# A graph layer on one core: 37 slots for blocks of x instead of 24, with refills spread out

## The diff under test

The tiles of the edge stage lie in two large tiles, edge_sb and work_sb, and a small spare_sb is new. Once the edge stage has ended they hold 7, 5 and 1 blocks of x, which makes 37 slots with the 24 over rows_io. SyncE loads 16 blocks over rows_io as before, then waits until the edge stage has ended, loads 13 blocks into the new slots, and goes on with 8 over rows_io. In the last stage the 61 refills are spread over 86 blocks, by a formula in the block's number, and each waits for a store that lies further back. The last store holds only the rows that no other store writes, and waits for none.

```diff
--- before.py
+++ after.py
@@ -47,7 +47,13 @@
 BLOCKS = -(-NODES // ROWS)
 HALVES = 2 * BLOCKS
 ASLOTS = 7
-XSLOTS = CHUNKS // 2
+XROWS = CHUNKS // 2
+XEDGE = 7
+XWORK = 5
+XSPARE = 1
+XSLOTS = XROWS + XEDGE + XWORK + XSPARE
+XFIRST = 16
+LATE = BLOCKS - XSLOTS
 LAG = 2
 RING = 4
 BACK = 3
@@ -77,9 +83,11 @@
 
         rows_io = sb("rows_io", [P, TILES * D])
         agg_in_sb = sb("agg_in_sb", [P, ASLOTS, BLOCK])
-        x_sb = rows_io[:, 0 : XSLOTS * BLOCK].rearrange("p (k f) -> p k f", k=XSLOTS)
-        feats = sb("feats", [P, CHUNKS, TPC * RBF])
-        src_all = sb("src_all", [P, GROUP, CHUNK], I32)
+        edge_sb = sb("edge_sb", [P, CHUNKS * TPC * RBF + GROUP * CHUNK])
+        feats = edge_sb[:, 0 : CHUNKS * TPC * RBF].rearrange("p (n k) -> p n k", n=CHUNKS)
+        src_all = edge_sb[:, CHUNKS * TPC * RBF :].bitcast(I32).rearrange("p (c i) -> p c i", c=GROUP)
+        work_sb = sb("work_sb", [P, XWORK * BLOCK + CHUNK])
+        spare_sb = sb("spare_sb", [P, XSPARE * BLOCK])
         dst_idx = sb("dst_idx", [P, TILES], I32)
         agg_idx = sb("agg_idx", [P, TILES], I32)
         src_cols = sb("src_cols", [P, 2, TILES])
@@ -102,19 +110,26 @@
         ln_a = sb("ln_a", [P, GT])
         ln_b = sb("ln_b", [P, GT])
         rsq = sb("rsq", [P, GT])
-        h = sb("h", [P, CHUNK])
-        hT = sb("hT", [P, CHUNK])
-        g = sb("g", [P, CHUNK])
         feat_in = sb("feat_in", [P, TPC * RBF])
         featT = sb("featT", [ONE + 1, P])
-        soft1 = sb("soft1", [P, CHUNK])
-        sumT = sb("sumT", [P, CHUNK])
-        act1 = sb("act1", [P, CHUNK])
-        msg = sb("msg", [P, CHUNK])
-
-        pairs = [sb(f"pairs{j}", [P, CHUNK - j * P]) for j in range(TPC)]
+        h, hT, g, soft1, sumT, act1, msg = (work_sb[:, k * CHUNK : (k + 1) * CHUNK] for k in range(7))
+
+        free = 7 * CHUNK
+        pairs, onward = [], [None]
+        for j in range(TPC):
+            pairs.append(work_sb[:, free : free + CHUNK - j * P])
+            free += CHUNK - j * P
+        for i in range(1, TPC):
+            onward.append(work_sb[:, free : free + i * P])
+            free += i * P
+        assert free <= XWORK * BLOCK + CHUNK
+
+        x_rows = [rows_io[:, k * BLOCK : (k + 1) * BLOCK] for k in range(XROWS)]
+        x_more = [spare_sb[:, k * BLOCK : (k + 1) * BLOCK] for k in range(XSPARE)]
+        x_more += [edge_sb[:, k * BLOCK : (k + 1) * BLOCK] for k in range(XEDGE)]
+        x_more += [work_sb[:, k * BLOCK : (k + 1) * BLOCK] for k in range(XWORK)]
+        x_sb = x_rows[0:XFIRST] + x_more + x_rows[XFIRST:]
         act2 = [sb(f"act2{k}", [P, CHUNK]) for k in range(RING)]
-        onward = [None] + [sb(f"onward{i}", [P, i * P])[:, :] for i in range(1, TPC)]
         ident = sb("ident", [P, P])
         ident_bf = sb("ident_bf", [P, P], BF16)
         ones_bf = sb("ones_bf", [P, P], BF16)
@@ -290,33 +305,43 @@
                     next_src(group * GROUP + c, c)
 
             def load_x(m, k):
-                sp.dma_start(x_sb[:, k, :], block_rows(x, m)).then_inc(x_in[k], 16)
+                sp.dma_start(x_sb[k], block_rows(x, m)).then_inc(x_in[k], 16)
 
             def load_agg(m, k):
                 sp.dma_start(agg_in_sb[:, k, :], block_rows(agg, m)).then_inc(agg_in[k], 16)
 
-            for m in range(XSLOTS):
-                sp.wait_ge(sum_ps, 2 * m + 3)
-                for j in range(TPC):
-                    sp.wait_ge(scattered[j], 16 * (2 * m + 2))
+            def load_x_over_rows(m, pair):
+                sp.wait_ge(sum_ps, 2 * pair + 3)
+                for j in range(TPC):
+                    sp.wait_ge(scattered[j], 16 * (2 * pair + 2))
                 load_x(m, m)
+
+            for m in range(XFIRST):
+                load_x_over_rows(m, m)
+            sp.wait_ge(feat_sb, CHUNKS)
+            sp.wait_ge(onward_sb, CHUNKS)
+            sp.wait_ge(sum_ps, CHUNKS)
+            for m in range(XFIRST, XFIRST + len(x_more)):
+                load_x(m, m)
+            for m in range(XFIRST + len(x_more), XSLOTS):
+                load_x_over_rows(m, m - len(x_more))
             sp.wait_ge(s_zero, 16 * (ZBLOCKS + 1))
             sp.wait_ge(agg_done, 1)
             for m in range(ASLOTS):
                 load_agg(m, m)
 
+            late = 0
             for m in range(BLOCKS):
                 if m + ASLOTS < BLOCKS:
                     sp.wait_ge(z2_ps, 2 * m + 2)
                     load_agg(m + ASLOTS, m % ASLOTS)
                 sp.wait_ge(added, 2 * m + 2)
-                if m == BLOCKS - 1:
-                    sp.wait_ge(stored[(m - 1) % XSLOTS], 16 * ((m - 1) // XSLOTS + 1))
-                sp.dma_start(block_rows(out, m), x_sb[:, m % XSLOTS, :]).then_inc(stored[m % XSLOTS], 16)
-                back = m - LAG
-                if back >= 0 and back + XSLOTS < BLOCKS:
-                    sp.wait_ge(stored[back % XSLOTS], 16 * (back // XSLOTS + 1))
-                    load_x(back + XSLOTS, back % XSLOTS)
+                new = (max(0, m * ROWS - (NODES - ROWS))) // RPP
+                sp.dma_start(block_rows(out, m)[new:P, :], x_sb[m % XSLOTS][new:P, :]).then_inc(stored[m % XSLOTS], 16)
+                while late < min(LATE, max(0, m - LAG) * LATE // (XSLOTS + LATE - 12)):
+                    sp.wait_ge(stored[late % XSLOTS], 16 * (late // XSLOTS + 1))
+                    load_x(late + XSLOTS, late % XSLOTS)
+                    late += 1
             for k in range(XSLOTS):
                 sp.wait_ge(stored[k], 16 * ((BLOCKS - 1 - k) // XSLOTS + 1))
 
@@ -363,7 +388,7 @@
 
             for m in range(BLOCKS):
                 gp.wait_ge(x_in[m % XSLOTS], 16 * (m // XSLOTS + 1))
-                rows = x_sb[:, m % XSLOTS, :].rearrange("p (r d) -> p r d", d=D)
+                rows = x_sb[m % XSLOTS].rearrange("p (r d) -> p r d", d=D)
                 gp.tensor_tensor(rows, rows, bo2_rows[:, :].rearrange("p (a d) -> p a d", a=1).to_broadcast([P, RPP, D]), ALU.add).then_inc(biased, 1)
 
 
@@ -828,7 +853,7 @@
                 if k == 0:
                     dve.wait_ge(biased, m + 1)
                 dve.wait_ge(o_ps, b + 1)
-                rows = x_sb[:, m % XSLOTS, k * CHUNK : (k + 1) * CHUNK]
+                rows = x_sb[m % XSLOTS][:, k * CHUNK : (k + 1) * CHUNK]
                 dve.tensor_tensor(rows, ps_o[b % RING][:, :], rows, ALU.add).then_inc(added, 1)
 
             for b in range(HALVES):
```

## The program it belongs to

```python
h = jnp.maximum(_layernorm(x, axis=-1), 0.0)      # x: 100000 x 128, f32
h = h @ W_in2f
Wij = ssp(edge_attr_20 @ W_f1 + b_f1) @ W_f2 + b_f2   # 25000 edges; ssp(t) = softplus(t) - log 2
Wij = Wij * edge_weight[:, None]
x_ij = h[dst] * Wij
agg = jax.ops.segment_sum(x_ij, src, num_segments=100000)
out = x + ssp(agg @ W_o1 + b_o1) @ W_o2 + b_o2
```

## Where the time went without the edit

| what | value |
|---|---|
| median of 3 runs | 974.56 us (973.08 to 975.88) |
| the profiled execution | 974.35 us, span 972.5 us |
| busy | PE 703.6, DVE 594.1, ACT 503.6, POOL 722.6 us |
| q1, the queues of the plain DMAs | 221.62 MB |
| last stage, first load of agg to the end | 619.73 to 972.5 us |

### Profiler output for the unedited kernel

The page is one execution under the profiler, slowest core; times in us unless marked ns, Lnnn a source line. Parts: engine busy times, 40 slices in busy tenths (PEclk is TensorE's granted clock), DMA queues, the critical chain, the costliest instruction groups (busy, mean ns, idle before and its releaser), DMA issues.

```text
span 972.5 us, 17507 instructions
## 1 busy us (share of the span) xinstructions
PE 703.6 (72%) x5338; PEld 631.0 (65%) x5338; DVE 594.1 (61%) x1929; ACT 503.6 (52%) x981; POOL 722.6 (74%) x502
## 2 busy tenths in 40 slices
PE   0078999599799899899993000397777777777797
PEld 0057888488688688688883000397777767677797
DVE  4267787387677577577662000196666666766697
ACT  0044555355455465455551000397676766667696
POOL 6777777777888888888788888899996566666600
PEclk9999999899899899899998555699999999999999
DMA  5987789977355454444974545699999999999996
GB/s 158 380 324 265 260 309 360 411 264 300 64 68 68 58 63 62 58 68 68 273 169 61 79 57 80 211 351 419 418 419 420 420 420 419 420 420 419 419 419 275
DMA packets 94321, 247.78 MB, mean 255 GB/s; under 512 B 12910, under 2 KB 40641, under 8 KB 88002
## 3 DMA queue, kind: packets, MB, share of 16 engines
q1 hardware_dynamic: 59778, 221.62, 58.2%
q0 software_dynamic: 34496, 25.72, 18.6%
HBM read 131.32 MB, written 115.97 MB: 254 GB/s over the span
## 4 chain that ended last, share of the span: by engine, by line
PE 28%; DMA 27%; POOL 23%; issue 12%; ACT 6%; DVE 3%; ACTq 1%; DVEq 0%; SPq 0%; POOLq 0%
DMA agg_in_sb<-agg 24%; POOL rows_io L344 14%; PE bank L490 9%; POOL agg L356 9%; PE bank L598 4%; PE bank L539 4%; PE bank L527 3%; PE bank L482 3%; ACT h L413 2%; PE ps_mask L490 2%; ACT soft L387 2%; DMA agg<-rows_io,agg_idx 1%; ACT sumT L391 1%; DMA out_dram<-rows_io 1%; PE bank L516 1%
## 5 line engine op out<-in xcount | busy, mean ns | idle before, releaser
L356 POOL DMA_INDIRECT agg<-rows_io,agg_idx x196 | 304.8, 1555 | 62.1 <-issue 56.1
L367 POOL TENSOR_TENSOR rows_io<-rows_io,bo_rows 128x1024 f32<-128x1024 f32 x98 | 229.4, 2364 | 76.7 <-DMA rows_io<-in_x_dram 74.8
L824 DVE SCALAR_TENSOR_TENSOR act<-act,bank 128x512 f32<-128x512 f32 x196 | 134.7, 687 | 197.0 <-ACT act L458 192.4
L598 PE MATMUL bank<-ident,agg_in_sb 128*128 128x128 f32 x784 | 122.6, 280 | 164.8 <-DMA agg_in_sb<-agg 164.8
L453 ACT ACTIVATE act<-bank,ln 128x512 f32<-128x512 f32 x196 | 134.9, 688 | 187.7 <-PE bank L598 184.2
L344 POOL DMA_INDIRECT rows_io<-in_x_dram,dst_idx x196 | 186.1, 949 | 61.8 <-issue 59.4
L598 PEld LDWEIGHTS bank<-ident,agg_in_sb 128*128 128x128 f32 x784 | 89.7, 143 | 178.8 <-issue 107.2
L490 PE MATMUL bank<-wo,act 128*128 128x128 f32 x1176 | 155.6, 275 | 1.0 <-DVE act L824 1.0
L490 PEld LDWEIGHTS bank<-wo,act 128*128 128x128 f32 x1176 | 142.9, 192 | 1.5 <-DVE act L824 1.0
L458 ACT ACTIVATE act<-act,half 128x512 f32<-128x512 f32 x196 | 139.5, 712 | 0.0
L516 PE MATMUL bank<-pairs,msg 128*128 128x512 f32 (+3 forms) x392 | 116.2, 440 | 0.4 <-DVE msg L777 0.4
(11 more groups left out here) (94 smaller groups left out, 970.2 us busy)
## 6 DMA issues: line engine op xcount, KB each, us to landing
agg<-agg_in_sb SPq DMA_DIRECT2D x49, 1024.0 KB
rows_io<-in_x_dram SPq DMA_DIRECT2D x98, 512.0 KB, 8.8
agg_in_sb<-agg SPq DMA_DIRECT2D x98, 512.0 KB, 9.7
out_dram<-rows_io SPq DMA_DIRECT2D x98, 512.0 KB, 10.3
src_all<-src_padded SPq DMA_DIRECT2D x49, 256.0 KB, 3.6
rows_io<-in_x_dram,dst_idx POOLq DMA_INDIRECT x196
agg<-rows_io,agg_idx POOLq DMA_INDIRECT x196, 3.3
agg<-agg_in_sb SPq DMA_DIRECT2D x1, 256.0 KB
```

Source lines behind the costliest of these rows:

```text
L356: gp.indirect_dma_start(agg[:, :], bass.IndirectOffsetOnAxis(agg_idx[:, t : t + 1], 0), rows_io[:, t * D : (t + 1) * D], None, compute_op= ...
L367: gp.tensor_tensor(rows, rows, bo2_rows[:, :].rearrange("p (a d) -> p a d", a=1).to_broadcast([P, RPP, D]), ALU.add).then_inc(biased, 1)
L598: tr = pe.transpose(ps_z2[u % RING][:, j * P : (j + 1) * P], agg_in_sb[:, slot, at : at + D], ident[:, :])
L824: dve.scalar_tensor_tensor(act2[k][:, :], act2[k][:, :], LOG_CAP, ps_z2[k][:, :], ALU.min, ALU.max).then_inc(act2_sb, 1)
```

## Expected

The prediction took the DMA engines to bound the last stage, at 419 GB/s. It summed -16.2 (bytes) - 4 (end) + 1.5 (adds) = -18.7 us, from 974.6 to 956.0 us, range 951.5 to 962.

## Timing with the edit

Change in run time: -1.6%.

The changed kernel takes 959.68 us (957.77 to 960.32) against 974.94 us (973.08 to 975.88) before, medians of four runs each: 15.3 us, or 1.6%, less. The ratio is 0.9843, 95% interval 0.9822 to 0.9863. The profiled execution spans 958.3 us, against 972.5 us.

The account below looks back on a forecast made before the run.

Parts of the forecast that it names:

- That DMA bounds the last stage: Last stage: DMA engines busy throughout from 820 to 860 us at 419 GB/s while PE, DVE and ACT each have idle time.
- 4 us at the end of the kernel: End of last stage: refills spread to within ten blocks of the end give 3 us back, the last store 1 us more.
- The last store: End of the kernel: the last store no longer waits for its neighbour, 1 us less.
- The adds: 1.5 us forecast: Scatter adds before the last stage: a burst of 13 more x loads costs their chain on POOL 1.5 us.
- The rival that did not come: Scatter adds: the burst holds them up for its whole length, 17 us, giving 974 us; same 0.03, slower 0.02.
- the term for the bytes: Last stage: thirteen transfers of x leave it at 1.25 us each, 16.2 us less.

## Looking back

### Why the prediction was right, and where it missed

**What made the kernel faster.** Thirteen blocks of x, 13 x 0.524 = 6.8 MB, moved out of a stage whose DMA engines are saturated into one where they have room. From about 40 us after its start to 20 us before its end the last stage runs at 419 GB/s in both kernels. It took 352.8 us and takes 336.7 us, 16.1 us less, where 6.8 MB at 419 GB/s make 16.2 us. What the queues of the plain DMAs moved in it (packets, MB, share of the engines' time), before, with 6 blocks moved and with 13:

```profile
q1 hardware_dynamic: 38880, 141.58, 98.7%
q1 hardware_dynamic: 37970, 138.25, 95.8%
q1 hardware_dynamic: 36962, 134.58, 97.7%
```

The last two also lack the 0.18 MB that the new last store leaves out, 0.4 us at that rate. About as much went the other way: the first 40 and the last 40 us of the stage lost 6.6 + 8.8 = 15.4 us of transfer time against 419 GB/s, where they had lost 6.4 + 8.4 = 14.8 us. With 6 blocks moved instead of 13 the stage took 344.5 us, and with 13 moved but the refills at their old pace 337.2 us, while refills spread with no block moved left it at 353.0 us and the kernel at 973.6 us against 974.2. These stages together show that the bytes set the length and the order of the refills nearly nothing.

**That DMA bounds the last stage** was the premise, and it held. The rate stayed at 419 GB/s while the engines did more per microsecond (VectorE 46 operations from 820 to 860 us instead of 43), and a load of agg took 14.7 us from issue to landing instead of 9.7 us without costing time. The longer landing comes with the spread: spread alone, with no block moved, a load of agg took 15.1 us, and with 13 blocks moved and the old pace 9.7 us. The Trainium skill, "DMA: Bandwidth & Descriptors", section "Where 436 GB/s comes from", puts the ceiling of the DMA fabric at 435 GB/s and says that transfers between HBM and SBUF are held to about 358 GB/s by the HBM side. The trace agrees with the first, 419 GB/s being 96% of it, and goes against the second: these transfers are all between HBM and SBUF, and this core, the only one at work, held 419 GB/s for over 250 us.

**The step that failed: 4 us at the end of the kernel.** The prediction said that after the last refill of x the rate falls, losing 9 us, and that refills spread to near the end give back 3 us, and the last store 1 us more. The runs show about nothing for the refills, 0.5 us of the last stage with 13 blocks moved and none with no block moved, and some 0.3 us for the store. The windows of the last 40 us (length, busy time of PE, its weight loads, VectorE, ScalarE and GpSimd, granted clock, DMA share, GB/s) show why, first of the kernel before:

```profile
932.50:942.50 10.00, 10.00 (x90) 9.82 (x89) 9.45 (x16) 9.55 (x16) 0.00 (x0) 1.00 1.02 417
942.50:952.50 10.00, 10.00 (x93) 10.00 (x92) 9.71 (x16) 9.79 (x16) 0.00 (x0) 1.00 1.02 413
952.50:962.50 10.00, 10.00 (x93) 10.00 (x92) 9.66 (x16) 9.77 (x16) 0.00 (x0) 1.00 0.70 281
962.50:972.50 10.00, 4.05 (x31) 3.40 (x29) 5.39 (x9) 1.74 (x3) 0.00 (x0) 0.90 0.53 214
```

and then of the kernel after:

```profile
918.30:928.30 10.00, 7.82 (x69) 7.63 (x70) 7.01 (x12) 7.07 (x12) 4.27 (x2) 1.00 1.03 419
928.30:938.30 10.00, 8.27 (x73) 7.89 (x72) 7.59 (x13) 7.64 (x13) 4.72 (x2) 1.00 1.03 419
938.30:948.30 10.00, 8.20 (x72) 7.82 (x71) 7.55 (x12) 7.60 (x12) 4.72 (x2) 1.00 0.67 273
948.30:958.30 10.00, 4.34 (x33) 3.68 (x31) 5.64 (x10) 2.00 (x4) 0.00 (x0) 0.92 0.52 198
```

Before, the last load of x lay well behind, and yet the rate was still 417 and 413 GB/s: one load of agg and one store in 2.66 us, the pace of compute, already ask for 1.048 MB / 2.66 us = 394 GB/s; the rest may be transfers left over in the queue, which no run isolates. The rate fell only as the last load of agg, issued at 949.41 us, came in: it was 408 GB/s from 952.5 to 954.5 us and 217 from 956.5 to 958.5 us. Then stores alone remain, 0.524 MB in 2.66 us or 197 GB/s. In the kernel after the last load of agg goes out at 931.08 us and takes longer to land, and the last two windows have nearly the same rates.

```profile
949.41 0.43 SPq L296 DMA_DIRECT2D agg_in_sb<-agg  x1
```
```profile
931.08 1.52 SPq L311 DMA_DIRECT2D agg_in_sb<-agg  x1
```

By the order of the program that end hangs on how far ahead agg can be loaded, seven slots, and on the compute of the last blocks. The change touches neither, and no run varied them. Taking what is missing to 419 GB/s in the last four windows of 10 us, 8.4 us of transfer time were lost before and 8.8 us are now. The reading failed because one window from 940 us to the end, at 307 GB/s, was taken for one regime, when it held 12 us at nearly the full rate and 20 us at 281 and 214 GB/s.

With the refills spread alone the last 40 us lost 7.4 us, 1.0 us less. But the first 40 us of the stage ran at 340 GB/s and lost 7.5 us, against 6.4 us before, at 352 GB/s. What the spread gave at the end it took at the start, as far as differences this small can be read.

**The last store** was a small part of the missed term. From the end of the last addition on VectorE to the end of the kernel it was 972.5 - 967.94 = 4.6 us before and is 958.3 - 954.02 = 4.3 us: 0.3 us, not 1 us. No run isolated it, and single traces differ by as much elsewhere.

**The adds: 1.5 us forecast, 2.1 us measured.** The mechanism held: transfers of x lengthen the adds' waits for each other. The kernel before had shown 2.4 us of such waits in its burst of 16 blocks (single steps of 2.93, 2.40 and 2.61 us instead of 1.86), which by proportion gives 1.9 us for 13. The size is not fixed by the number of blocks: with the same code up to the last stage and only the later refills at their old pace the 13 loads cost 2.8 us, with 6 blocks in the burst it was 1.6 us, and with the 13 dealt out over 90 us also 1.6 us. That 1.5 came near 2.1 is partly luck, as two traces of the same code lie 0.7 us apart.

**The rival that did not come: the burst holding up the adds for its whole 17 us.** From 521 to 541 us an add took 7.1 us (median) to land after its issue, 8.5 us at most, against 3.3 us in the same stretch before. Minimum, median and maximum, before and after:

```profile
DMA to landing us min/median/max: 3.3/3.3/3.9
DMA to landing us min/median/max: 7.0/7.1/8.5
```

Each add waits for the one four before it, which was issued 4 x 1.86 = 7.4 us earlier. So landing can more than double before anything waits, and only the few that passed 7.4 us cost time. The Trainium skill, "DMA: Bandwidth & Descriptors", section "Queues, rings and completion order", says that a DMA engine takes turns between queues, a packet at a time. The trace agrees as far as it goes: with up to 13 blocks of x queued ahead, over 16 us of transfers, no add took more than 8.5 us, and 8.0 us in the second run of the same code.

**The sum.** -16.2 - 4 + 1.5 = -18.7 us was forecast, 956.0 us. In the profiled executions it was -16.1 in the last stage, the end of the kernel included, and +1.9 ahead of it, -14.2 us; in the medians -15.3 us, 959.7 us. The time lay inside the range of 951.5 to 962 us, with the term for the end of the kernel missed nearly whole; that it did so rests on the term for the bytes, which was right, and on a range wide enough for the rest.

### What to carry to other kernels

In a stage that holds the DMA rate flat, count the bytes: each block moved to a stage with room is worth its size over that rate, here 1.25 us for 512 KB, less what it costs there. Rearranging the same transfers was worth little here. Before a falling rate at the end is taken for idle capacity, cut it into short windows and ask which stream of transfers ended at each step; only a change that touches that stream gets it back. When bulk transfers are put under a chain of small dependent ones, compare the landing time under load with the slack that the chain's depth gives. And before half a microsecond is put down to a change, look how far two traces of the same code lie apart.

### What the runs showed that was not expected

Longer landing cost nothing here: with the refills spread, loads of agg took 14.7 us instead of 9.7 us to land at the same 419 GB/s. And the delay of the adds does not go with the number of blocks that move beside them: three loads issued together held an add up by 1.04 us (the step of 2.90 us to 591.00 us in the kernel with the loads dealt out), where the other groups of three held the adds up by 0.1 us or not at all. Six new blocks in a burst cost 1.6 us in all, and thirteen 2.1 us in one trace and 2.8 us in another of the same code.
